# TensorE's turn order in a planned kernel: second turns of shared blocks after every main turn

### Which function is being tuned?

```python
# layer 0: diffusion;   layer 1: mean of the neighbours
x = _layernorm(x + relu((inv_deg[:, None] * A_prime @ x) @ W.T + b))   # A_prime = a*adj + (1-a) on the diagonal
x = _layernorm(x + x @ W_self + (adj @ x / deg) @ W_neigh)
# layer 2: three rounds, five products that reach the result
for _ in range(3):
    v = mlp_uv(adj @ u)
    u = mlp_vu(adj @ v)
x = _layernorm(x + v)
# layer 3: one product with adj, one with its transpose
x = _layernorm(x + (adj / deg_rows) @ x @ W_in + (adj.T / deg_cols) @ x @ W_out)
```

### What was edited?

The three lists from which a turn is picked are searched in another order. Before: due part turns, then main turns, then any part turn. After: main turns, then due part turns, then any part turn. The rules that say when a turn is ready, the order of the loads and the amount of work are the same; the orders of instructions on the three engines and the buffers that visits get follow from the plan.

```diff
     def pick_turn(self):
 
         due = [w for w in self.parts if ORDER[w.p + 1, w.row] <= self.ended]
-        for part, waiting in ((True, due), (False, self.pending), (True, self.parts)):
+        for part, waiting in ((False, self.pending), (True, due), (True, self.parts)):
             for w in waiting:
                 if ("landed", w.v) not in self.at:
                     break
```

### Where does the old version spend its time?

The page is one execution under the profiler, slowest core; times in us unless marked ns, Lnnn a source line. Parts: engine busy times, 40 slices in busy tenths (PEclk is TensorE's granted clock), DMA queues, the critical chain, the costliest instruction groups (busy, mean ns, idle before and its releaser), DMA issues.

```text
span 1746.8 us, 19571 instructions
## 1 busy us (share of the span) xinstructions
PE 1730.8 (99%) x7788; PEld 1407.9 (81%) x7788; DVE 1198.8 (69%) x1229; ACT 1011.6 (58%) x1277; POOL 0.2 (0%) x4
## 2 busy tenths in 40 slices
PE   9999999999999999999999999999999999999998
PEld 5477888888888888888888887888788888888886
DVE  6988787966565546654565547554697658899995
ACT  1466765444466557765665447544565545667774
POOL 0000000000000000000000000000000000000000
PEclk9999999999999999999999999999999999999999
DMA  9998987455655557364656557555766657999994
GB/s 379 420 383 333 376 319 277 157 193 207 241 227 193 217 198 305 120 240 172 241 193 221 189 208 273 185 201 180 271 225 221 253 203 301 370 355 356 383 383 160
DMA packets 68107, 450.99 MB, mean 258 GB/s; under 512 B 7216, under 2 KB 11440, under 8 KB 14128
## 3 DMA queue, kind: packets, MB, share of 16 engines
q1 hardware_dynamic: 63792, 447.64, 67.9%
q10 hardware_dynamic: 4224, 2.10, 0.4%
HBM read 447.61 MB, written 2.10 MB: 257 GB/s over the span
## 4 chain that ended last, share of the span: by engine, by line
PE 95%; DVE 2%; ACT 1%; DMA 1%; issue 0%; SPq 0%; DVEq 0%; ACTq 0%
PE ps_main L1080 18%; PE ps_main L1082 18%; PE ps_main L1081 18%; PE ps_part L1082 9%; PE ps_part L1081 9%; PE ps_part L1080 9%; PE ps_main L1086 5%; PE ps_rows L1096 4%; DVE pool L1070 1%; DMA land<-in_at 1%; PE ps_h L1090 1%; PE ps_h L1091 1%; PE ps_h L1092 1%; ACT pool L748 1%; PE ps_h L1080 0%; PE ps_h L1082 0%
## 5 line engine op out<-in xcount | busy, mean ns | idle before, releaser
L1070 DVE TENSOR_TENSOR pool<-land,pool 128x2048 fp32r<-128x2048 f32 x374 | 853.2, 2288 | 403.9 <-ACT pool L748 285.3
L748 ACT CAST pool<-land 128x2048 fp32r<-128x2048 f32 x310 | 591.5, 1911 | 368.7 <-PE ps_part L1082 186.5
L1080 PE MATMUL ps_main<-pool,x_hi 128*128 128x512 f32 x1464 | 578.1, 395 | 4.2 <-DVE x_lo L1011 2.9
L1081 PE MATMUL ps_main<-pool,x_hi 128*128 128x512 f32 x1464 | 570.1, 389 | 0.0
L1082 PE MATMUL ps_main<-pool,x_lo 128*128 128x512 f32 x1464 | 570.0, 389 | 0.0
L1080 PEld LDWEIGHTS ps_main<-pool,x_hi 128*128 128x128 f32 x1464 | 275.1, 188 | 63.2 <-issue 5.1
L1082 PEld LDWEIGHTS ps_main<-pool,x_lo 128*128 128x128 f32 x1464 | 274.8, 188 | 57.5
L1081 PEld LDWEIGHTS ps_main<-pool,x_hi 128*128 128x128 f32 x1464 | 275.1, 188 | 56.5 <-issue 1.7
L1080 PE MATMUL ps_part<-pool,x_hi 128*128 128x512 f32 x712 | 280.2, 394 | 0.0
L1081 PE MATMUL ps_part<-pool,x_hi 128*128 128x512 f32 x712 | 277.2, 389 | 0.0
L1082 PE MATMUL ps_part<-pool,x_lo 128*128 128x512 f32 x712 | 277.1, 389 | 0.0
(11 more groups left out here) (115 smaller groups left out, 895.2 us busy)
## 6 DMA issues: line engine op xcount, KB each, us to landing
land<-in_at SPq DMA_DIRECT2D x333, 1024.0 KB, 4.9
land<-in_a SPq DMA_DIRECT2D x64, 1024.0 KB, 5.6
land<-in_a_rows SPq DMA_DIRECT2D x24, 1024.0 KB, 8.5
x_res<-in_x SPq DMA_DIRECT2D x8, 256.0 KB, 11.0
out<-h ACTq DMA_DIRECT2D x8, 256.0 KB, 5.4
land<-in_at SPq DMA_DIRECT2D x4, 256.0 KB, 4.6
agg<-in_xt SPq DMA_DIRECT2D x4, 256.0 KB, 13.7
h<-in_xt SPq DMA_DIRECT2D x4, 256.0 KB, 7.6
```

What stands on the lines that cost most here:

```text
L748: nc.scalar.copy(pool[:, HI[v], :], loaded(v)).then_inc(act_groups, 1)
L1070: nc.vector.tensor_tensor(pool[:, RAW[v], :], loaded(v), pool[:, HI[v], :].bitcast(F32), ALU.subtract).then_inc(lo_done, 1)
L1080: nc.tensor.matmul(bank[:, :], tile(hi, jt), block_hi, start=t.first and j == 0, stop=False)
L1081: nc.tensor.matmul(bank[:, :], tile(hi, jt), block_lo, start=False, stop=False)
```

### What were the times without the change?

| | value |
|---|---|
| median of 3 runs | 1748.11 us (1748.02 to 1749.33) |
| the profiled execution, its own time | 1748.69 us |
| its span in the profile | 1746.8 us |
| TensorE matmul busy | 1730.8 us (99%) |
| VectorE busy | 1198.8 us (69%) |
| ScalarE busy | 1011.6 us (58%) |
| moved by DMA | 450.99 MB, mean 258 GB/s |
| the chain that ended last | TensorE 95%, VectorE 2%, ScalarE 1%, DMA 1% |
| TensorE clock granted | 0.998 of full speed |

### What was expected?

TensorE was taken to bound the kernel, its matmuls filling 1730.85 us of a 1747 us span. About 0.2 us lost at each of seven product ends gave 1748.1 + 1.4 = 1749.5 us, range 1744.5 to 1757 us.

### Did it help?

Change in run time: +1.0%.

The kernel became slower: 1766.8 us median (1764.56 to 1767.7) against 1748.57 us, a ratio of 1.0100 (95% interval 1.0088 to 1.0112), or 18.2 us. The profiled execution took 1767.7 us, its span 1765.8 us, 19.0 us more than before.

The account below looks back on a forecast made before the run.

Parts of the forecast that it names:

- the three-bank limit ends the delay soon: At product ends: postponing of due part turns stops soon, because main turns of the fourth row wait for the first row's parts.
- What moves: At seven product ends: about 35 of 178 part turns, each behind one to five main turns, 3 to 14 us later.
- Nearly cancel: At seven product ends: held-back loads against postponed parts as gap filler, a little more loss, about 0.2 us each.
- little to win: TensorE between the start and the tail: at most the idle time there, some 5 us, can be won.
- only idle time can change: TensorE, whole kernel: with no matmul added or removed, the change can only alter its idle time.
- The rival in which postponed turns close the gaps of 1.45 us: Product starts: parts kept as filler close three gaps of about 1.4 us, giving 1744 us; faster by over 0.2%: chance 0.20.
- Held buffers: Product ends: a due part turn frees two buffers, so postponing it holds loads back; no separate size given.

### Why was the prediction wrong?

Forecast was 1749.5 us with at most 1757 us; measured were 1766.8 us.

- **The main cause.** A main turn adds a block to its own row's sum; a part turn uses the block again, and the row of the next product is complete only with its part sum. The changed order lets TensorE run the main turns of three rows to their ends while the first of these rows still lacks part turns. All three PSUM banks for main sums then hold finished sums, and TensorE stands until ScalarE has copied the part sum out (the spill) and VectorE has added it. This happens three times, at the start of products 1 and 2 and where product 7 meets product 8, for 7.13, 2.93 and 2.27 us, 12.3 us together; the kernel before has no such wait ahead of a main turn. With part turns of rows that already hold a finished bank put back ahead of main turns, and all else as changed, the kernel took 1748.5 us, as before the change.
- **The step that failed** was "the three-bank limit ends the delay soon", taken as a bound on the cost. It is the cost: the limit does end the delay, but by leaving TensorE nothing to run for 12.3 us. I had noted that the fourth row waits for the first row's parts and did not go on to ask what TensorE does in the time of the spill and the add. At the first gap they last 0.6 us each, but each stands behind 2 us passes in the order of its engine, and ScalarE's pass had itself waited for a load, so that the first bank came back 7.5 us after the last part matmul started.
- **What moves** was estimated well in number and too short in delay at the places that cost. I expected about 35 part turns, each behind one to five main turns; by the plans (the orders that the class `Plan` simulates before the program is built) 27 stand later, 17 of them, in products 3 to 6, behind one to three main turns and without loss. Ahead of the last part turns of the three rows that caused the gaps stand six, six and ten more main turns than before.
- **"Nearly cancel", 0.2 us at each of seven product ends**, was therefore mis-sized and misplaced. With the new order for product 1 alone the kernel took 9.7 us longer, for products 3 to 7 alone 3.3 us longer; products 3 to 6 show no growing lag at all. The plan of the changed kernel already ends 10.1 us later than that of the kernel before (1750.9 in place of 1740.8 us, by its own durations, which know no lower clock): the direction stood in it, not the full size.
- **The clock was left out of the sum.** Behind the 7.13 us gap the matmuls started 0.43 us apart in place of 0.23, for 5.7 us; the granted clock was 0.50 from 317 to 322.5 us, the lower of its two levels (1.2 GHz of 2.4). With that gap filled by 28 matmuls that add nothing the same turn ran at 0.23 us, and the twelve matmuls behind the gap took 2.8 us less. The Trainium skill, "TensorE: Matmul & The Clock Gate", section "HAM oscillation — how this bites in real kernels", says that a long enough wait between groups of matmuls in mid-kernel throttles the array again, so that the next group starts slow; the trace agrees, with this 2.8 us.
- **Right** were that no matmul is added or removed, and that there was little to win: no order that was run had a median below 1748.5 us. That only idle time can change was not right: with the same matmuls TensorE's busy time rose by 5.6 us, most of it at the lower clock. The rival in which postponed turns close the gaps of 1.45 us fell: the windows from 1000 and 1200 us still hold 1.45 us each.
- **Held buffers**, the other loss that was forecast, did not show: in the run that took 1748.5 us the first row's spill came 13 us later than before, at no cost, because a bank came free in time.

The sum closes roughly. The gaps are 12.3 us. The lower clock adds some 4.4 us behind the first two: 2.8 us measured, and 1.6 us estimated for the second, whose matmuls stood 0.43 in place of 0.23 us apart from 507.3 to 510.6 us. About 2 us arose ahead of any turn that the change moves, in the first 100 us of the profiled execution, where TensorE was idle 1.2 us longer at a granted clock of 0.98 in place of 1.00. These 2 us do not come from the order: the last of product 0's row matmuls (`ps_rows`) started at 278.5 us in place of 276.7, but at 277.1 us in the kernel with the first gap filled, which has the same order of turns. Together it is about 19 us, the difference of the spans.

### What carries over to other kernels?

A turn that completes an accumulator is worth more than its length: it starts the chain that gives the accumulator back. An order of work should finish one bank while other ready work still covers its evacuation; an order that always starts new sums first can fill every bank and then wait, as it did here at three places. When a limit on buffers or banks ends a delay, ask what the engine does at that moment, and count the evacuation with the queues that it stands in, not by its own length: here 7.13 us for a copy and an add of 1.2 us. Where the order comes from a simulation, read its total and its idle times before the run.

### What did the runs show of the hardware?

The same wait can cost a lower clock in one execution and not in another. The 2.27 us gap in front of product 8's third row was followed by matmuls at full clock in the changed kernel (granted 1.00 from 1616 to 1626 us) and in the kernel with the first gap filled (the same gap, granted 1.00 from 1612 to 1622 us), and by matmuls 0.42 us apart, until 1605.4 us, where the order was changed for products 3 to 7 alone (granted 0.89 from 1595 to 1610 us). Windows of the changed kernel and of the last one:

```profile
1616.00:1626.00 10.00, 7.88 (x39) 6.64 (x40) 7.39 (x8) 5.77 (x5) 0.00 (x0) 1.00 0.75 293
```

```profile
1595.00:1610.00 15.00, 12.73 (x54) 10.38 (x53) 9.94 (x10) 7.61 (x7) 0.00 (x0) 0.89 0.68 255
```

So a short gap's price has a part that one trace cannot tell; the 3.3 us measured for 2.27 us of idle time contains it. One execution of each kernel was profiled, so whether the kernel decides it, or it changes from execution to execution, is open, and so is the reason.
